# Tap weights in PSUM, keys formed between convolution blocks, norms in four parts, experts' turn one block later

### What does this kernel compute?

```python
x = x + conv0(_ln_c(x))          # binarized 5-tap convolutions, PReLU, binarized 3x1/1x3 convolution, PReLU
t = t + graph_experts(_ln_t(t))  # attention over 262144 edges gives each token's scores; top 2 of 4 experts
x = x + x_gate(_ln_c(x))         # pooled channel attention
t = t + routed_experts(_ln_t(t)) # 8 experts, 2 per image, then a layer norm
x = x + deform(_ln_c(x))         # deformable 3x3 convolution, batch norm, ReLU
t = t + graph_experts(_ln_t(t))  # as above, other weights and edges
x = x + whiten(_ln_c(x))         # grouped whitening
t = t + experts8(_ln_t(t))       # top 2 of 8 experts, computed densely

def _ln_t(v, eps=1e-05):
    m = jnp.mean(v, axis=-1, keepdims=True)
    s = jnp.var(v, axis=-1, keepdims=True)
    return (v - m) / jnp.sqrt(s + eps)

# deform: four corners per tap, weighted, summed, then one product with w
sampled = corner(y0, x0, (1 - fy) * (1 - fx)) + corner(y0, x0 + 1, (1 - fy) * fx) + corner(y0 + 1, x0, fy * (1 - fx)) + corner(y0 + 1, x0 + 1, fy * fx)
```

### Which lines change?

- Sampling: the corner weights of eight tiles at a time are copied from SBUF into a PSUM bank, and the multiplication reads them there.
- First graph layer: the edges are loaded at the start of the program. The marking of keys is cut into pieces that stand between the blocks of the first convolutions, the filling into pieces between those of the second; the keys have homes of their own for that. The norm comes before the sort instead of after the split. The counting of keys is cut into eight pieces of two instead of four of four, in both graph layers.
- Every norm works in four parts of 16 tiles. ScalarE forms the squares as well as the roots; TensorE's turn waits for the parts that it reads, and the projection, pooling or gate logits follow the turn block by block.
- Experts: the turn of a block's sum stands after the first two down products of the next block, and VectorE's addition moves with it.

```diff
+        first_keys = [carve(at + k * EC, EC) for k in range(2)]; at += 2 * EC
+        first_dst = BIG[:, B * W1G * W1G // 2:B * W1G * W1G // 2 + EC].bitcast(I32)
...
-        edges = [[idx_all, lo_all.bitcast(I32)], None]
-        key_homes = [(key[0], key[1], rank, hi_all), tuple(BIG[:, k * EC:(k + 1) * EC] for k in range(4))]
+        edges = [[first_keys[1].bitcast(I32), first_dst], None]
+        rank_homes = [T[:, 32 * k:32 * (k + 1), :].rearrange("q t c -> q (t c)") for k in range(2)]
+        key_homes = [(*first_keys, *rank_homes), tuple(BIG[:, k * EC:(k + 1) * EC] for k in range(4))]
...
         def dve_norm(dve, ch, src, dst, scratch, eps):
             width = src.shape[2]
             n = count["dve_norm"] = count["dve_norm"] + 1
-            ch(nc.vector.tensor_reduce(st[:, 0, :], src, AX, ALU.add))
-            ch(nc.vector.tensor_scalar(st[:, 1, :], st[:, 0, :], 1.0 / width, None, ALU.mult))
-            ch(nc.vector.tensor_tensor(dst, src, over(st[:, 1, :], width, 2), ALU.subtract))
-            ch(nc.vector.tensor_tensor(scratch, dst, dst, ALU.mult))
-            ch(nc.vector.tensor_reduce(st[:, 0, :], scratch, AX, ALU.add))
-            nc.vector.tensor_scalar(st[:, 2, :], st[:, 0, :], 1.0 / width, eps, ALU.mult, ALU.add).then_inc(sem("var_ready"), 1)
-            dve.wait_ge(sem("std_ready"), n)
-            ch(nc.vector.reciprocal(st[:, 2, :], st[:, 3, :]))
-            nc.vector.tensor_tensor(dst, dst, over(st[:, 2, :], width, 2), ALU.mult).then_inc(sem("y_ready"), 1)
-            dve.wait_ge(sem("y_ready"), n)
-        def act_std(act):
+            done = PARTS * (n - 1)
+            def centre(c):
+                at = slice(c * NPT, (c + 1) * NPT)
+                ch(nc.vector.tensor_reduce(st[:, 0, at], src[:, at, :], AX, ALU.add))
+                ch(nc.vector.tensor_scalar(st[:, 1, at], st[:, 0, at], 1.0 / width, None, ALU.mult))
+                nc.vector.tensor_tensor(dst[:, at, :], src[:, at, :], over(st[:, 1, at], width, 2), ALU.subtract).then_inc(sem("norm_centred"), 1)
+            def variance(c):
+                at = slice(c * NPT, (c + 1) * NPT)
+                dve.wait_ge(sem("norm_squared"), done + c + 1)
+                ch(nc.vector.tensor_reduce(st[:, 0, at], scratch[:, at, :], AX, ALU.add))
+                nc.vector.tensor_scalar(st[:, 2, at], st[:, 0, at], 1.0 / width, eps, ALU.mult, ALU.add).then_inc(sem("var_ready"), 1)
+            def scale(c):
+                at = slice(c * NPT, (c + 1) * NPT)
+                dve.wait_ge(sem("std_ready"), done + c + 1)
+                ch(nc.vector.reciprocal(st[:, 2, at], st[:, 3, at]))
+                nc.vector.tensor_tensor(dst[:, at, :], dst[:, at, :], over(st[:, 2, at], width, 2), ALU.mult).then_inc(sem("y_ready"), 1)
+            centre(0)
+            for c in range(PARTS):
+                if c + 1 < PARTS:
+                    centre(c + 1)
+                variance(c)
+                if c:
+                    scale(c - 1)
+            scale(PARTS - 1)
+            dve.wait_ge(sem("y_ready"), done + PARTS)
+        def act_norm(act, dst, scratch, copies=None):
...
+            def square(c):
+                at = slice(c * NPT, (c + 1) * NPT)
+                act.wait_ge(sem("norm_centred"), done + c + 1)
+                nc.scalar.activation(scratch[:, at, :], dst[:, at, :], ACT.Square).then_inc(sem("norm_squared"), 1)
+            def root(c):
+                at = slice(c * NPT, (c + 1) * NPT)
+                act.wait_ge(sem("var_ready"), done + c + 1)
+                nc.scalar.activation(st[:, 3, at], st[:, 2, at], ACT.Sqrt).then_inc(sem("std_ready"), 1)
+            square(0)
+            for c in range(PARTS):
+                if c + 1 < PARTS:
+                    square(c + 1)
+                root(c)
+                if copies and c >= 2:
+                    copies(c - 2)
+            if copies:
+                copies(PARTS - 2)
+                copies(PARTS - 1)
...
+        def pe_turn(pe, n, ready, after=None):
+            def follow(g):
+                if after:
+                    pe.wait_ge(sem("turned_copied"), n * NB + g + 1)
+                    after(g)
             for g in range(NB):
                 k = n * NB + g
+                ready(g * TPB)
                 if k >= 2:
                     pe.wait_ge(sem("turned_copied"), k - 1)
                 for j in range(TPB):
                     mm = nc.tensor.transpose(ps[g % 2][0:C, j * P:(j + 1) * P], Y[:, g * TPB + j, :], ident[:, :])
                 mm.then_inc(sem("turned"), 1)
-        def act_turn(act, n, dst):
-            for g in range(NB):
+                if g >= 2:
+                    follow(g - 2)
+            follow(NB - 2)
+            follow(NB - 1)
...
-        def dve_conv0(dve, ch):
+        def dve_conv0(dve, ch, mark, fill):
...
-            dve.wait_ge(sem("pads_zero"), 3)
-            with dve.Fori(0, B) as b:
-                ch.enter(b, 4)
+            dve.wait_ge(sem("pads_zero"), 4)
+            next(mark)
+            for b in range(B):
+                image = slice(b, b + 1)
                 for h in range(2):
...
+                    next(mark, None)
+            assert next(mark, "marked") == "marked"
+            for b in range(B):
...
                     nc.vector.scalar_tensor_tensor(z2[h][0:C], z1[h][0:C], 0.0, z2[h][0:C], ALU.max, ALU.add).then_inc(sem("conv2_prelu"), 1)
+                next(fill)
...
+            for _ in fill:
+                pass
...
-                if j % 4 == 3:
+                if j % 2:
...
             L = LAYER[l]
+            if l == 1:
+                dve_split_keys(dve, ch, 1)
+            dve_norm(dve, ch, X[:, :, :], Y[:, :, :], T[:, :, :], 1e-5)
             if l == 0:
-                for _ in dve_mark_keys(dve, ch, 0):
-                    pass
-                for _ in dve_fill_keys(dve, ch, 0):
-                    pass
                 for _ in dve_sort_keys(dve, 0):
                     pass
-            dve_split_keys(dve, ch, l)
-            dve_norm(dve, ch, X[:, :, :], Y[:, :, :], T[:, :, :], 1e-5)
+                dve_split_keys(dve, ch, 0)
...
-            act_turn(act, (0, 3)[l], ut_block)
+            act_norm(act, Y[:, :, :], T[:, :, :], lambda c: act_turn(act, (0, 3)[l], ut_block, c))
...
+            def project(g):
+                for t in range(g * TPB, (g + 1) * TPB):
+                    mm = nc.tensor.matmul(ps[2 + t // 32][:, (t % 32) * F:(t % 32 + 1) * F], UT[:, t * P:(t + 1) * P], W_gat, start=True, stop=True)
+                if g + 1 == NB:
+                    mm.then_inc(sem("node_h"), 1)
+            pe_turn(pe, (0, 3)[l], lambda t: pe.wait_ge(sem("y_ready"), normed((2, 8)[l], t)), project)
...
+            for u in range(U + 2):
+                gate(u, u // halves, u)
+            with dve.Fori(0, NB - 1) as i:
+                for u in range(2, U + 2):
+                    gate(i * U + (U + u), i * E + (U + u) // halves, u)
+                    if u == 3:
+                        add(i, bass.ds(i * TPB, TPB))
+            add(NB - 1, slice((NB - 1) * TPB, NB * TPB))
...
+            def back(i):
                 pe.wait_ge(sem("mix_copied"), i + (g0 + 1))
                 pe.wait_ge(sem("mix_added"), i + (g0 + 1))
                 alone(pe)
                     mm = nc.tensor.matmul(ps[6][:, j * C:(j + 1) * C], mix_out[:, j * P:(j + 1) * P], twice[:, :], start=True, stop=True)
                 mm.then_inc(sem("mix_turned"), 1)
...
+                    first(i * U + (u + 2), u + 2, i + 1 if u + 2 >= U else i)
+                    if u == 0:
+                        if i:
+                            pe.wait_ge(sem("mix_copied"), i + g0)
+                        for p in range(3):
+                            nc.tensor.matmul(ps[4][0:C, :], b2_part[p], gates_T[:, i * BLK:(i + 1) * BLK], start=(p == 0), stop=False)
+                    pe.wait_ge(sem("mix_gated"), i * U + (v0 + u + 2 + 4))
+                    alone(pe)
+                    nc.tensor.matmul(ps[4][0:C, :], W2[:, u * C:(u + 1) * C], gated[u % 4], start=False, stop=(u + 2 == U)).then_inc(sem("mix_down"), 1)
+                    nc.tensor.matmul(ps[4][C:P, :], W2[:, (u + 1) * C:(u + 2) * C], gated[(u + 1) % 4], start=(u == 0), stop=(u + 2 == U)).then_inc(sem("mix_down"), 1)
+                    if u == 0 and i:
+                        back(i - 1)
+            back(NB - 1)
...
+            WQ_TILES = 8
+            wq_here = ps[4][:, 0:WQ_TILES * TAPS * 4].rearrange("q (t k d) -> q t k d", t=WQ_TILES, d=4)
...
+                if m % WQ_TILES == 0:
+                    ch(nc.vector.tensor_copy(wq_here, wq[:, m:m + WQ_TILES]))
                 dve.wait_ge(sem(f"got_q{s}"), (m // 2 + 1) * (16 * TAPS))
                 alone(dve)
-                ch(nc.vector.tensor_tensor(got_q[s], got_q[s], wq[:, m:m + 1].rearrange("q t k d -> q (t k) d").unsqueeze(3).to_broadcast([P, TAPS, 4, C]), ALU.mult))
```

(97 more changed lines are left out.)

24 lines of the change are left out of this document (6 added, 18 removed).

### What does the profiler show before the change?

How to read it: one execution, slowest core, us unless ns; L and a number is a source line. 1 busy time by engine, 2 the same in 40 slices (tenths; PEclk the granted TensorE clock), 3 DMA queues, 4 the chain that set the end, 5 groups by cost and what they waited for, 6 DMA issues and landing times.

```text
span 5018.9 us, 67034 instructions
## 1 busy us (share of the span) xinstructions
PE 2634.5 (52%) x16461; PEld 1844.0 (37%) x16461; DVE 2918.4 (58%) x5917; ACT 1520.4 (30%) x3900; POOL 2225.4 (44%) x2161
## 2 busy tenths in 40 slices
PE   5500466666664835322222221466666664844898
PEld 2200455555553332122122221355555553334222
DVE  4599366666666353473566666366666666345444
ACT  1100255555553312000000000255555553410444
POOL 1000277777773000177888883277777773000000
PEclk9755555555555956655555555555555555965999
DMA  3000211111110010422222221211111110000000
GB/s 112 19 0 0 25 8 8 8 8 8 8 8 4 1 23 0 99 76 87 73 77 79 79 80 43 24 8 8 8 8 8 8 8 4 1 10 17 1 1 17
DMA packets 142659, 133.93 MB, mean 27 GB/s; under 512 B 86505, under 2 KB 122089, under 8 KB 141529
## 3 DMA queue, kind: packets, MB, share of 16 engines
q0 software_dynamic: 75776, 91.03, 9.9%
q1 hardware_dynamic: 66776, 41.58, 3.6%
HBM read 102.71 MB, written 21.36 MB: 25 GB/s over the span
## 4 chain that ended last, share of the span: by engine, by line
PE 43%; DVE 17%; POOL 15%; issue 10%; ACT 10%; SPq 1%; DMA 1%; DVEq 1%; POOLq 0%; ACTq 0%
PE ps L880 16%; POOL ARENA L1357 13%; PE ps L1143 4%; PE ps L864 4%; PE ps L1162 4%; PE ps L871 3%; ACT Y L814 2%; ACT T L814 2%; ACT T L819 2%; ACT Y L819 2%; POOL got_s L525 2%; PE ps L432 2%; DVE ARENA L639 2%; DVE ARENA L640 2%; PE ps L1148 1%
## 5 line engine op out<-in xcount | busy, mean ns | idle before, releaser
L525 POOL DMA_INDIRECT got_s<-tab_s,idx_s x1504 | 1421.9, 945 | 582.1 <-issue 479.3
L1357 POOL DMA_INDIRECT ARENA<-quads,idx_q x576 | 755.0, 1311 | 281.9 <-issue 268.8
L810 ACT ACTIVATE ARENA<-ARENA,lo_s 128x128 bf16<-128x128 f32 x1504 | 480.5, 390 | 35.3 <-ACT lo_s L806 0.7
L880 PE MATMUL ps<-T 128*128 128x160 f32 x1504 | 465.8, 491 | 6.1 <-DVE T L741 6.1
L880 PE MATMUL ps<-Y 128*128 128x160 f32 x1504 | 462.0, 488 | 3.2 <-DVE Y L741 3.2
L1083 DVE TENSOR_TENSOR ARENA<-ARENA,ps 128x512 f32<-128x512 f32 x390 | 250.5, 684 | 302.0 <-ACT ARENA L1111 302.0
L1507 PE MATMUL ps<-ident,ARENA 128*128 128x128 f32 x256 | 69.6, 428 | 673.9 <-DVE ARENA L1422 673.9
L880 PEld LDWEIGHTS ps<-T 128*128 128x128 f32 x1504 | 395.0, 330 | 6.5 <-issue 6.5
L880 PEld LDWEIGHTS ps<-Y 128*128 128x128 f32 x1504 | 391.9, 328 | 4.1 <-issue 3.8
L1418 DVE TENSOR_TENSOR ARENA<-ARENA 128x2304 f32<-128x2304 f32 x64 | 163.8, 2560 | 373.2 <-DMA ARENA<-quads,idx_q 373.2
L1111 ACT ACTIVATE ARENA<-ps,cols 128x512 f32<-128x512 f32 x390 | 247.0, 684 | 317.2 <-PE ps L1143 317.1
(11 more groups left out here) (393 smaller groups left out, 5472.6 us busy)
## 6 DMA issues: line engine op xcount, KB each, us to landing
got_s<-tab_s,idx_s POOLq DMA_INDIRECT x1504
quads<-zerob SPq DMA_DIRECT2D x1, 9344.0 KB, 31.5
ARENA<-quads,idx_q POOLq DMA_INDIRECT x576, 2.7
BIG<-BIG SPq DMA_DIRECT2D x4, 2048.0 KB, 12.4
quads<-Y SPq DMA_DIRECT2D x128, 64.0 KB, 1.7
X<-in_x_tok SPq DMA_DIRECT2D x1, 2048.0 KB, 8.1
ARENA<-in_L_src SPq DMA_DIRECT2D x2, 1024.0 KB, 5.0
ARENA<-in_L_dst SPq DMA_DIRECT2D x2, 1024.0 KB, 7.6
```

What stands on the lines that cost most here:

```text
L525: nc.gpsimd.indirect_dma_start(got_s[s][:, t, :], None, tab_s, bass.IndirectOffsetOnAxis(idx_s[s][:, t:t + 1].bitcast(U32), 0)).then_inc(s ...
L810: nc.scalar.activation(apart[:, t, :], iota_lo, ACT.Abs, bias=lo_s[s][:, t:t + 1], scale=-1.0).then_inc(sem(f"apart_ready{l}"), 1)
L880: mm = nc.tensor.matmul(ps[4 + q % 2][:, 0:HI * ROW_S], lo_hot[s][:, t, :], spread[s][:, t].rearrange("q i f -> q (i f)"), start=False, st ...
L1357: nc.gpsimd.indirect_dma_start(got_q[s][:, k, :, :].rearrange("q d c -> q (d c)"), None, quads, bass.IndirectOffsetOnAxis(idx_q[s][:, k:k ...
```

### What were the times without the change?

| what | us |
|---|---|
| median of the runs | 5018.78 |
| the profiled execution, its own time | 5020.66 |
| its span | 5018.9 |
| VectorE, TensorE, GpSimd, ScalarE busy | 2918.4, 2634.5, 2225.4, 1520.4 |
| 63 to 153: first convolutions | PE busy 88.9, DVE 30.4 |
| 153 to 214: second convolution | PE busy 41.1, DVE 33.5 |
| 214 to 495: first keys, sort, split | DVE busy 269.0, PE 0.0 |
| 495 to 560: norm, turn, projection | DVE busy 26.6, PE 36.2 |
| 1590 to 1755: gates and experts of the first graph layer | PE busy 123.0 |
| 2110 to 3075: deformable sampling | POOL busy 755.5, DVE 572.3 |
| 4255 to 4400: gates and experts of the second graph layer | PE busy 121.0 |
| 4654 to 5018: the last experts | PE busy 341.6 |

### What happened to the run time?

Faster: a run takes 5.5% less time than it did.

The kernel after takes 4744.3 us (median of 4, 4742.8 to 4749.8) where the kernel before took 5018.7 us beside it: a ratio of 0.9454, 95% interval 0.9439 to 0.9469, 274 us less. The forecast was 4740 us.

A forecast was written before the change was run, and what follows sets the result against it. It added four parts on stretches that set the end (VectorE's keys, norms, TensorE's idle time before experts' turns, POOL's gathers in sampling): 113 + 50 + 42 + 75 = 280 us off 5018.8, so 4740 us, range 4690 to 4800.

The forecast's parts named there:

- Keys: First graph layer: marking and filling between convolution blocks, turn and projection hidden behind the sort; net 113 us off.
- The forecast's own terms: First graph layer: edges load 8, marking and counting 56, filling 50, turn and projection 38; charged 5, 20, 11 left over.
- Sampling: Deformable sampling: with weights in PSUM, gathers under VectorE's multiplication speed up; 1.2 us for 64 tiles, 75 us off.
- VectorE's own chain: Sampling tile: 9.9 us of work plus 4.4 us until data land; double buffer begins to bind near 13.4 us.
- Experts' turn: Expert stages: TensorE's idle 0.87 us per block before the turn goes away; 48 blocks, 42 us off.
- Norms: Eight other norms: turn, projection or pooling begin some 10 us before a norm's end; about 50 us off.

### Why was the prediction right, and which step of it was not?

The time was forecast at 4740 us and came out at 4744.3; the sum of 280 us stands against 274. The main cause is what was forecast: work that ran end to end now runs side by side, above all VectorE's forming of the first graph layer's keys beside TensorE's convolutions, whose 108.6 us now cost 36. By the traces the parts are keys 122 us, sampling 82, experts' turn 46, and 26 that are left of the 276 in all for the norms and what follows them. Three of these were put too low and one too high by about twice. That the sum came within 6 us is luck: the errors cancel.

- **Keys: 113 us forecast, 122 measured.** With the marking and filling put together again behind the convolutions the kernel took 4821.5 us, 77 more than after; in the trace 108.6 us of VectorE work cost 36 us where it stands between the blocks. The forecast had charged 5, 20 and 11 us for overflow in the first convolutions, in the second and for what is left over; the trace shows 2, 22 and 12. Of the other 49 us, 38 are turn and projection, now under the sort, and 8 the edges' load. The forecast's own terms (8, 56, 50 and 38 off, 5, 20 and 11 charged) make 116 us, not the 113 that it wrote.
- **Sampling: 75 us forecast, 82 measured in the loop.** With the corner weights read from SBUF again the kernel took 4818.7 us and the loop 928.0 us instead of 854.8: 73 us for the operand's place. A gather issued under VectorE's multiplication takes 2.43 us when both of its operands are in SBUF and 0.95 us when one is in PSUM, and GpSimd sets the pace. The 9 us besides, in the tiles with counting, now two counts each instead of four, had no term. The forecast also had VectorE's own chain begin to bind near 13.4 us a tile, though its two terms (9.9 and 4.4 us) make 14.3. In the sort phase, where the tile takes 13.6 us, it doesn't: the next gather still starts 0.30 us behind the one before. It does where VectorE counts: there GpSimd waits four times, 0.8 to 0.9 us, for VectorE to hand out the next indices, and tiles take 11.6 and 12.9 us by turns, where those without key work take 11.6. The Trainium skill ("VectorE: DVE Perf Modes", the section on why PSUM operands drop a tier) says that an fp32 operation with a PSUM operand runs at one element per cycle at most. That costs nothing here, as the trace shows: 2.556 us in the mean with the PSUM operand, 2.560 without.
- **Experts' turn: 42 us forecast, 46 measured in the three stages.** With the turn back at the block's end the kernel took 4797.0 us, 53 more than after. A block gains 1.07 us, not 0.87: the wait, and 0.2 us of the bias products, which had stood by themselves.
- **Norms: 50 us forecast, 26 left for them in the traces. This is the step that failed.** The forecast took it that turn, projection and pooling keep their length when they begin 10 us earlier. They do begin earlier, but in the kernel before TensorE turned all blocks in a stretch, at a granted clock of 0.69 in its first 5 us and 1.00 in the other 7 (0.7 us a block); it fell to 0.50 only in the projection behind. With turn and projection by turns the clock stays at 0.50 throughout: a block takes 2.80 us where it took 0.70 and 1.64. Of the 0.46 us more, 0.29 lie in the turn and 0.17 in the projection, for which the clock was at 0.50 nearly all the time before as well. So the projected tokens of the second graph layer come only 2 us earlier, counted from the norm's start (59.6 us instead of 62.0). With norms in four parts but the projection, pooling and logits behind the whole turn the kernel took 4721.0 us, and the same distance was 53.5 us, 8.5 gained of the 10 forecast. With norms in one part and the followers behind the turn it took 4755.2 us. So the parts bring 34 us, and the block by block order takes 21 to 23 of them back. What is left of the 26, some 14 us, no run takes apart; ScalarE's squares, which every kernel here keeps, shorten a norm by 0.8 us (22.8 us instead of 23.6, both in one part).

The Trainium skill ("TensorE: Matmul & The Clock Gate", on the clock gate) tells of two clocks, 1.2 and 2.4 GHz, between which the engine moves with its recent activity. The profile's 0.50 and 1.00 are these two, and the trace agrees that work goes slower at the lower: the same alternating instructions ran 1.55 us a block at 0.96 and 2.81 at 0.50. But the clock didn't follow the time in which TensorE was busy: in the kernel before it stood at 1.00 in 7 us of turns with 6.1 us busy, and at 0.50 in the last 22 us of the projection with 21.3 busy.

What stays open: why the projection, plain or by turns, lets the clock fall and turns in a stretch raise it, with 0.83 over the turn where norms have one part and 0.78 over most of it where its first blocks came in pieces. The runs show that it is so in four kernels, not by what rule.

### What carries over to other kernels?

Where one engine works alone for 100 us and another loop leaves it half idle, cut that work into pieces no longer than the gap: 108.6 us cost 36 here, 22 of them in the second convolution, where pieces of 4.7 us stood in idle times of some 2.6 us a block, and 12 for what was left over. A VectorE operation that runs beside GpSimd's gathers should have one operand in PSUM if it has two tensors, since each gather issued under it is otherwise held to its end: 73 us here, with the operation itself no slower. Before splitting a stage so that TensorE can begin early, look at its granted clock by kind of work: begin early, but keep together the work during which the clock rises. Here that was the turn, and projecting between its blocks cost more than half of what the early start had won.

### What did the hardware show unexpectedly?

- A gather held by a VectorE operation ends 0.82 us behind that operation's end, however long it had waited. Of two such operations back to back (L702, L703 of the sort) it waits for the one under which it was issued: in the kernel after a gather issued at 2600.98 under the first, which ends at 2602.08, ends at 2602.90, while the second runs to 2603.22. So the sort still holds two gathers in each tile, for 1.92 to 1.98 us each. VectorE's counting operations with one tensor (2.29 us each) held no gather (0.94 to 0.95 us under them); with the weights in SBUF tiles with two of them took 12.8 to 12.9 us and tiles without key work 12.9 to 13.0.
- TensorE's clock stayed at 0.50 through 36 us of turns and projections in alternation, in which it was busy for 35.96. In the kernel before it fell from 1.00 to 0.50 within the first microseconds of a projection without a gap.
- ScalarE's squares in parts take 1.06 us per 1024 elements. A norm of four parts takes 22.9 us and one of one part 22.8, both with the squares on ScalarE, against 23.6 with the squares on VectorE: the splitting by itself costs and saves next to nothing.
